# Query-key products from rounded halves, stacked in the contraction, for pairs 1 to 3

## The chip, the cores and the metric

One core of one Trainium2 chip runs the whole program. The metric is the device time of one execution in microseconds (us); less is better.

## The reference

The input x is 8 sequences of 256 tokens with 128 features; a context ctx has the same shape. Two layers follow each other, each added to its input.

```
q = layernorm(x); k = v = ctx;  8 heads of 16 features
ig, fg = gates of [q, k, v] (linear, per head and token)
F = cumsum(log_sigmoid(fg));  log_D[s,t] = F[s] - F[t] + ig[t] for t <= s, else -inf
m[s] = max_t log_D[s,t];  D = exp(log_D - m)
C = (q k^T / 4) * D
h = C v / (max(|sum_t C|, exp(-m)) + 1e-6);  per-head layernorm, * norm_w
x = x + h
x = x + shared experts (2) + top-4 of 16 routed experts (gelu, 64 wide) of layernorm(x)
```

All of it is in float32. `float32r` (F32R in the code) is a 32-bit type whose values are rounded to fewer mantissa bits; a product of two such operands is one matmul of TensorE's faster kind. The kernel keeps precision where it uses it by splitting an operand into a rounded half (`hi`) and what is left of it (`lo`).

## The kernel before

The 8 sequences are taken as 4 pairs (512 tokens each); a unit u is half the heads (4) of one sequence, so a pair has 4 units and there are 16. The first stage, the attention, runs over slots v = 0 to 15, one unit each; the second, the experts, over 36 chunks, one slot each, behind it. Each engine has its own program with its instructions written out in order (`for v in range(SLOTS)`, with i, r = divmod(v, 4)); engines meet only through semaphores. What an instruction waits for holds up all that is behind it on its engine.

In a slot, for a unit u: TensorE makes the exponents (`exponents`, L866 and L870, from rounded halves Gst, Mst and selectors), ScalarE takes their exp into D (`decay`, L619), GpSimd sets the upper triangle of D to zero (`causal`, L449), TensorE makes the query-key products into pQK (`products`, L889), VectorE multiplies them with D into C (`weigh`, L1211), TensorE multiplies C with the values (`heads`, L919 to L924), and ScalarE copies the result (`take_heads`, L626). `turn_heads` turns it back and VectorE normalizes it (`normalizers`, `centre_heads`); `finish` on GpSimd adds it to x. D and C have two buffers, pE and pQK one.

Once per pair: statistics and shift of the first layernorm on VectorE (`first_stats` L1139, `first_shift`), its scale and normalized rows on ScalarE (`first_rstd`, `first_norm`; for pair 1 on GpSimd, `second_pair_norm`), their turn on TensorE (`turn_queries`) and the scaled copy (`take_queries`, L574) into qT; the gate products (`gates`, L829 and L834), their softplus (`take_gates`), the scans (`gate_rows`, L1161 to L1181), their factors (`token_factors`, `query_factors`, `turn_rows`, `read_rows`). In slot v TensorE runs exponents(v+1), then heads(v-1), then products(v+1).

Before, products come in whole float32. keys holds the turned context twice, with every other head of 16 rows in either copy and zeros between, loaded by 8 small transfers of 16 rows per pair (`load_keys`), so that a matmul of 32 rows gives one head. A unit takes 16 matmuls, 2 heads at a time:

```
for e in range(2):
    for k in range(TILES):
        for group in range(2):
            rows = slice((2 * q + group) * 32, (2 * q + group + 1) * 32)
            last = nc.tensor.matmul(pQK[:, 2 * group + e, k, :], keys[rows, e, ...], qT[rows, i % 2, t:t + P], ...)
```

All inputs come through the queue of SyncE, in the order of its program; the constants come through that of ScalarE.

## Time and profile before

| | us |
|---|---|
| median of 3 runs | 168.05 |
| lowest, highest | 167.07, 169.76 |
| the profiled execution's own time | 166.88 |
| its span (first to last instruction) | 165.2 |

Rows of the profile come from the one profiled execution. A start is counted from the start of its span. "Idle before" is what an engine waited ahead of an instruction, with the instruction or transfer that ended the wait. PE is TensorE, PEld its weight loads, DVE VectorE, ACT ScalarE, POOL GpSimd, SP SyncE; SPq rows are transfers that it issues.

### The profile page before, as it was taken

What the parts mean: (1) busy time and instruction counts of PE and PEld (TensorE: products, weight loads), DVE (VectorE), ACT (ScalarE), POOL (GpSimd) and SP (SyncE); (2) the same over time, 40 slices, a digit from 0 to 9 for tenths busy, and PEclk for the clock granted to TensorE, in tenths of its full rate; (3) what the DMA queues carried; (4) which work ended last, traced back from release to release, by engine and by line L of the source; (5) the groups of instructions that cost most, each with busy time, mean ns of one, the idle gap of its engine ahead of it and who ended that gap; (6) DMA issues with size and microseconds to landing.
All of it is one profiled execution on the core that took longest, in us unless ns stands there. A gap on an engine that the chain in (4) does not pass through costs nothing.

```text
span 165.2 us, 3468 instructions
## 1 busy us (share of the span) xinstructions
PE 146.9 (89%) x1145; PEld 106.6 (65%) x1145; DVE 112.1 (68%) x334; ACT 108.2 (65%) x228; POOL 103.0 (62%) x106
## 2 busy tenths in 40 slices
PE   6778789899998899999969969969959999999991
PEld 2244577677767677677747646557847888887830
DVE  2569278988899979797799988632289354553701
ACT  3263828495767778796654587287988887877801
POOL 8706662222560908749999298659756897987910
PEclk9999999999999999999999999999999999999999
DMA  5978990000000000000000000000000993994202
GB/s 152 288 195 274 275 250 12 0 6 0 4 0 0 4 0 0 4 2 0 4 2 4 2 0 0 2 0 0 4 0 20 248 223 92 235 228 119 63 1 64
DMA packets 10864, 11.47 MB, mean 69 GB/s; under 512 B 1200, under 2 KB 7360, under 8 KB 10848
## 3 DMA queue, kind: packets, MB, share of 16 engines
q1 hardware_dynamic: 10608, 10.69, 25.3%
q10 hardware_dynamic: 240, 0.57, 1.2%
q8 instruction: 9, 0.15, 0.4%
q14 instruction: 7, 0.06, 0.1%
HBM read 10.14 MB, written 1.11 MB: 68 GB/s over the span
## 4 chain that ended last, share of the span: by engine, by line
PE 48%; DVE 24%; POOL 8%; issue 7%; ACT 5%; DMA 4%; ACTq 1%; DVEq 0%; POOLq 0%
PE pQK L889 4%; DMA spread<-consts 4%; DVE C L1211 3%; PE pE L1005 3%; PE pE L1006 2%; PE pE L866 2%; PE pE L1007 2%; PE pT L1033 2%; PE pT L1035 2%; PE pT L1034 2%; PE pH L1033 2%; DVE Mrow L1169 2%; DVE vw L1202 2%; PE pH L1035 2%; PE pH L1034 2%
## 5 line engine op out<-in xcount | busy, mean ns | idle before, releaser
L449 POOL TENSOR_SCALAR_AFFINE_SELECT D<-D 128x1024 f32<-128x1024 f32 x16 | 18.1, 1129 | 26.7 <-ACT D L619 26.7
L1211 DVE TENSOR_TENSOR C<-pQK,D 128x1024 f32<-128x1024 f32 x16 | 19.4, 1213 | 6.2 <-POOL D L449 3.8
L706 ACT ACTIVATE sel<-spares 128x512 fp32r<-128x512 f32 x29 | 18.2, 627 | 4.3 <-PE pH L1035 2.4
L619 ACT ACTIVATE D<-pE 128x1024 f32<-128x1024 f32 x16 | 16.3, 1016 | 6.8 <-PE pE L870 6.7
L889 PE MATMUL pQK<-qT,keys 32*128 32x128 f32 x256 | 18.6, 282 | 1.3 <-DVE C L1211 0.7
L1348 DVE TENSOR_TENSOR spares<-pQK,spares 128x512 f32<-128x512 f32 x16 | 10.9, 684 | 12.2 <-ACT spares L696 8.0
L889 PEld LDWEIGHTS pQK<-qT,keys 32*128 32x128 f32 x256 | 15.7, 186 | 4.9 <-issue 4.9
L504 POOL TENSOR_TENSOR Mst<-spares,sel 128x512 fp32r<-128x512 f32 x10 | 13.0, 1305 | 5.7 <-ACT sel L706 5.7
L504 POOL TENSOR_TENSOR Gst<-spares,sel 128x512 fp32r<-128x512 f32 x10 | 12.9, 1294 | 3.1 <-ACT sel L706 2.8
L866 PE MATMUL pE<-sel,Gst 128*128 128x256 f32 x64 | 11.8, 306 | 2.7 <-DVE Gst L1173 2.1
L866 PEld LDWEIGHTS pE<-sel,Gst 128*128 128x128 f32 x64 | 8.6, 188 | 5.2 <-DVE Gst L1173 3.6
L504 POOL TENSOR_TENSOR sel<-spares,sel 128x512 fp32r<-128x512 f32 x9 | 11.6, 1293 | 0.1
L626 ACT ACTIVATE hT<-pH 128x256 f32<-128x256 f32 x16 | 6.1, 378 | 7.7 <-PE pH L924 7.7
L1005 PE MATMUL pE<-x2hi,up_hi 128*128 128x512 f32 x24 | 10.7, 445 | 0.0
L870 PE MATMUL pE<-Mst,sel 128*128 128x256 f32 x64 | 10.3, 282 | 0.0
L650 ACT ACTIVATE x2hat<-x_sb,shift,rstd 128x128 f32<-128x128 f32 x16 | 6.8, 484 | 4.6 <-DVE shift L1279 4.6
L1348 DVE TENSOR_TENSOR spares<-pQK,keys 128x512 f32<-128x512 f32 x8 | 5.5, 690 | 6.0 <-ACT pQK L696 6.0
L1007 PE MATMUL pE<-x2hi,up_lo 128*128 128x512 f32 x24 | 9.5, 394 | 0.0
L1006 PE MATMUL pE<-x2lo,up_hi 128*128 128x512 f32 x24 | 9.5, 394 | 0.0
L870 PEld LDWEIGHTS pE<-Mst,sel 128*128 128x128 f32 x64 | 8.7, 188 | 0.0
L493 POOL TENSOR_TENSOR x2lo<-x2T,x2hi 128x512 fp32r<-128x512 f32 x4 | 5.1, 1276 | 4.8 <-ACT x2hi L662 4.8
L921 PE MATMUL pH<-qdec,state 128*128 128x128 f32 x32 | 7.8, 326 | 0.0
(201 smaller groups left out, 397.3 us busy)
## 6 DMA issues: line engine op xcount, KB each, us to landing
keys<-gate_rows_hbm SPq DMA_DIRECT2D x8, 256.0 KB, 5.5
x_sb<-x SPq DMA_DIRECT2D x4, 256.0 KB, 5.1
ctxT<-ctx_cols SPq DMA_DIRECT2D x4, 256.0 KB, 4.9
ctx_sb<-ctx_rows SPq DMA_DIRECT2D x4, 256.0 KB, 5.3
keys<-ctx_cols SPq DMA_DIRECT2D x32, 32.0 KB, 3.7
D<-gate_rows_hbm SPq DMA_DIRECT2D x4, 256.0 KB, 4.3
C<-gate_rows_hbm SPq DMA_DIRECT2D x4, 256.0 KB, 7.1
out<-spares SPq DMA_DIRECT2D x3, 256.0 KB, 5.8
```

The lines of the kernel that those rows point to most:

```text
L449: nc.gpsimd.affine_select(out=d, in_=d, pattern=[[0, UHEADS * TILES], [1, P]], compare_op=ALU.is_ge, fill=0.0, base=0, channel_multiplier= ...
L504: nc.gpsimd.tensor_tensor(gact_lo[n % 3], gact[n % 4], gact_hi[n % 3].bitcast(F32), ALU.subtract).then_inc(gact_lo_ready, 1)
L619: nc.scalar.activation(D[:, u % 2, :, :, :].rearrange("p h k s -> p (h k s)"), pE[:, :, :, :].rearrange("p h k s -> p (h k s)"), ACT.Exp). ...
L706: nc.scalar.activation(gact_hi[n % 3], gact[n % 4], ACT.Copy).then_inc(gact_hi_ready, 1)
L866: nc.tensor.matmul(pE[:, 2 * half:2 * half + 2, k, :], Gst[:, i % 2, k * P:(k + 1) * P], sel[:, r:r + 2, :], start=(k == 0), stop=False, s ...
L870: last = nc.tensor.matmul(pE[:, j, :, :], sel[:, bb * HEADS + q * UHEADS + j, :], Mst[:, i % 2, :], start=False, stop=True, skip_group_che ...
L889: last = nc.tensor.matmul(pQK[:, 2 * group + e, k, :], keys[rows, e, a + k * P:a + (k + 1) * P], qT[rows, i % 2, t:t + P], start=True, sto ...
L1005: nc.tensor.matmul(up_bank(n), up_hi[:, w], x2hi[:, t], start=True, stop=False)
L1006: nc.tensor.matmul(up_bank(n), up_hi[:, w], x2lo[:, t], start=False, stop=False)
L1007: nc.tensor.matmul(up_bank(n), up_lo[:, w], x2hi[:, t], start=False, stop=True).then_inc(up_in_psum, 1)
L1211: nc.vector.tensor_tensor(C[:, u % 2, :, :, :].rearrange(flat), pQK[:, :, :, :].rearrange(flat), D[:, u % 2, :, :, :].rearrange(flat), ALU ...
L1348: nc.vector.tensor_tensor(gact[n % 4], spread_bank(n), other, ALU.mult).then_inc(gact_ready, 1)
```

## The change

Pair 0 keeps its whole float32 products. For pairs 1 to 3 the turned context and the scaled queries are each split into a rounded half and a rest, on ScalarE and GpSimd. SyncE writes each half twice to HBM, in the order hi, lo, hi, lo for keys and hi, hi, lo, lo for queries. GpSimd issues transfers that read them back as stacks: the 128 partitions of key_stack hold 32 rows of two heads by 4 halves; query_stack has the same rows, with the queries of the one head in the first 64 partitions of one block of columns, those of the other in the last 64 of another, and zeros elsewhere. One matmul of 128 rows and 256 columns then adds all four products of halves for two heads; a unit takes 4.

For this, loads, statistics, normalized rows, the turn and the copy of the queries and the gate products of pair 1 move to other slots; the second copies of buffers of the second stage go into rooms that the first no longer uses. The diff, without its unchanged lines, without new semaphores, buffers of the second stage and comments:

```
-keys = sb("keys", [P, 2, NT * P])
-spares = sb("spares", [P, 12 * PTOK])
+x2hi = sb("x2hi", [P, NT * P], F32R)
+x2lo = sb("x2lo", [P, NT * P], F32R)
+key_hi, key_lo = x2hi[:, 2 * PTOK:3 * PTOK], x2hi[:, 3 * PTOK:4 * PTOK]
+query_hi, query_lo = x2lo[:, 2 * PTOK:3 * PTOK], x2lo[:, 3 * PTOK:4 * PTOK]
+key_stack = sb("key_stack", [P, 2, GROUPS, PTOK], F32R)
+query_room = sb("query_room", [P, 16 * PTOK], F32R)
...
-    def load_ctx(i):
-        t = slice(i * PTILES, (i + 1) * PTILES)
+    def load_ctx_cols(i):
...
-        sp.dma_start(ctx_sb[:, t, :], cr[i]).then_inc(ctx_loaded[i], 16)
-    def load_keys(i):
-        sp.wait_ge(keys_zeroed, min(i, 1) + 1)
-        cols = slice(i * PTOK, (i + 1) * PTOK)
+    def load_ctx_rows(i):
+        sp.dma_start(ctx_sb[:, i * PTILES:(i + 1) * PTILES, :], cr[i]).then_inc(ctx_loaded[i], 16)
+    def load_keys():
+        sp.wait_ge(keys_zeroed, 1)
...
-            sp.dma_start(keys[rows, head % 2, cols], ctx_cols[rows, cols]).then_inc(keys_loaded[i], 16)
+            sp.dma_start(keys[rows, head % 2, :], ctx_cols[rows, 0:PTOK]).then_inc(keys_loaded, 16)
+    def write_queries(i):
+        sp.wait_ge(query_hi_ready, i)
+        sp.dma_start(halves_hbm[1, i][:, 0:2, :], twice(query_hi)).then_inc(queries_out[i - 1], 16)
+        sp.wait_ge(query_lo_ready, i)
+        sp.dma_start(halves_hbm[1, i][:, 2:4, :], twice(query_lo)).then_inc(queries_out[i - 1], 16)
+    def write_keys(i):
+        sp.wait_ge(key_hi_ready, i)
+        sp.dma_start(halves_hbm[0, i][:, 0:3:2, :], twice(key_hi)).then_inc(keys_out[i - 1], 16)
+        sp.wait_ge(key_lo_ready, i)
+        sp.dma_start(halves_hbm[0, i][:, 1:4:2, :], twice(key_lo)).then_inc(keys_out[i - 1], 16)
+    def twice(half):
+        return half.bitcast(F32).unsqueeze(1).to_broadcast([P, 2, PTOK])
...
-    load_ctx(0)
+    load_ctx_cols(0)
+    load_ctx_rows(0)
...
-    load_keys(0)
-    load_ctx(1)
-    load_keys(1)
+    load_ctx_cols(1)
+    load_keys()
+    write_keys(1)
+    load_x(2)
+    load_ctx_rows(1)
+    write_queries(1)
+    load_ctx_cols(2)
+    load_x(3)
+    load_ctx_rows(2)
+    load_ctx_cols(3)
...
+    load_ctx_rows(3)
...
-        load_x(i)
-        load_ctx(i)
-        load_keys(i)
+        write_keys(i)
+        write_queries(i)
...
     def store(g, tiles):
...
+    def low_queries(i):
+        pool.wait_ge(query_hi_ready, i)
+        if i >= 2:
+            pool.wait_ge(queries_out[i - 2], 32)
+        nc.gpsimd.tensor_tensor(query_lo[:, :], qT[:, i % 2, :], query_hi[:, :].bitcast(F32),
+                                ALU.subtract).then_inc(query_lo_ready, 1)
+    def low_keys(i):
+        pool.wait_ge(key_hi_ready, i)
+        if i >= 2:
+            pool.wait_ge(keys_out[i - 2], 32)
+        nc.gpsimd.tensor_tensor(key_lo[:, :], ctxT[:, i * PTOK:(i + 1) * PTOK], key_hi[:, :].bitcast(F32),
+                                ALU.subtract).then_inc(key_lo_ready, 1)
+    def stack_queries(i):
+        pool.wait_ge(queries_out[i - 1], 32)
+        pool.wait_ge(stacks_zeroed, 2)
+        if i >= 3:
+            pool.wait_ge(QK_in_psum, 4 * (i - 1))
+        for a in range(2):
+            nc.gpsimd.dma_start(query_stack[i % 2][64 * a:64 * a + 64, :, a, :],
+                                halves_hbm[1, i].rearrange("(g a d) x t -> a (d x) g t", a=2, d=HD)[a]
+                                ).then_inc(queries_stacked[i - 1], 16)
+    def stack_keys(i):
+        pool.wait_ge(keys_out[i - 1], 32)
+        if i >= 3:
+            pool.wait_ge(QK_in_psum, 4 * (i - 1))
+        nc.gpsimd.dma_start(key_stack[:, i % 2, :, :],
+                            halves_hbm[0, i].rearrange("(g r) x t -> (r x) g t", r=2 * HD)
+                            ).then_inc(keys_stacked[i - 1], 16)
+    def first_key_halves():
+        pool.wait_ge(ctxT_loaded[1], 16)
+        nc.gpsimd.tensor_copy(key_hi, ctxT[:, PTOK:2 * PTOK]).then_inc(key_hi_ready, 1)
+        low_keys(1)
     def second_pair_norm():
...
-        for k in range(PTILES):
+        for k in range(PTILES // 2):
...
-        last.then_inc(xhat_ready, 1)
+        last.then_inc(xhat_half, 1)
...
     def causal(u):
...
-    nc.gpsimd.memset(keys[:, :, 0:PTOK], 0.0).then_inc(keys_zeroed, 1)
+    nc.gpsimd.memset(keys[:, :, :], 0.0).then_inc(keys_zeroed, 1)
...
-    nc.gpsimd.memset(keys[:, :, PTOK:], 0.0).then_inc(keys_zeroed, 1)
+    nc.gpsimd.memset(query_stack[1].bitcast(F32), 0.0)
...
+    first_key_halves()
...
+    low_queries(1)
...
-    values(1)
+    stack_keys(1)
+    nc.gpsimd.memset(query_stack[0][:, 3:4, :, :].bitcast(F32), 0.0).then_inc(stacks_zeroed, 1)
...
+        if r == 1 and 1 <= i and i + 1 < PAIRS:
+            stack_queries(i + 1)
...
+            stack_queries(1)
+            values(1)
+        if v == 1:
+            low_keys(2)
+        if v == 2:
+            stack_keys(2)
+        if v == 5:
+            low_keys(3)
+        if v == 8:
+            stack_keys(3)
+        if r == 3 and i + 2 < PAIRS:
+            low_queries(i + 2)
+        if v == 2:
...
     def take_queries(i):
...
+        if i == 2:
+            act_e.wait_ge(QK_in_psum, 4)
...
-            act_e.wait_ge(QK_in_psum, 4 * (i - 1))
...
+    def high_queries(i):
+        if i >= 2:
+            act_e.wait_ge(queries_out[i - 2], 32)
+        nc.scalar.activation(query_hi[:, :], pS[:, :], ACT.Copy, scale=HD ** -0.5).then_inc(query_hi_ready, 1)
+    def high_keys(i):
+        act_e.wait_ge(ctxT_loaded[i], 16)
+        if i >= 2:
+            act_e.wait_ge(keys_out[i - 2], 32)
+        nc.scalar.activation(key_hi[:, :], ctxT[:, i * PTOK:(i + 1) * PTOK], ACT.Copy).then_inc(key_hi_ready, 1)
...
     def take_gates(i):
...
+    first_rstd(1)
...
-    first_rstd(1)
+    first_norm(1)
...
+    take_queries(1)
+    high_queries(1)
+    decay(0)
...
-    decay(0)
...
-    take_queries(1)
+    first_rstd(2)
...
-        if r == 1 and i + 1 < PAIRS:
+        if r == 3 and i + 2 < PAIRS:
+            take_queries(i + 2)
+            high_queries(i + 2)
+        if r == (1 if i else 0) and i + 1 < PAIRS:
...
-        if r == 0 and 1 <= i and i + 1 < PAIRS:
-            take_queries(i + 1)
-        if r == 3 and i + 2 < PAIRS:
-            first_norm(i + 2)
+        if v == 1:
+            first_norm(2)
+            high_keys(2)
+        if v == 4:
+            first_norm(3)
+        if v == 5:
+            high_keys(3)
...
-        if r == 1 and i + 2 < PAIRS:
-            first_rstd(i + 2)
+        if v == 2:
+            first_rstd(3)
...
-        if i == 0:
-            pe.wait_ge(xhat_half, 1)
-        if i >= 2:
-            pe.wait_ge(rows_read, i)
+        if i < 2:
+            pe.wait_ge(xhat_half, i + 1)
+        else:
+            pe.wait_ge(gate_steps, GATE_STEPS * (i - 1) + G_STEP)
...
+            pe.wait_ge(query_hi_ready, i)
+        if i >= 2:
+            pe.wait_ge(rows_read, i)
...
+        if 1 <= i and i + 1 < PAIRS:
+            pe.wait_ge(query_hi_ready, i + 1)
...
-        pe.wait_ge(qT_ready, i + 1)
-        pe.wait_ge(keys_loaded[i], 16 * HEADS)
...
-        for e in range(2):
-            for k in range(TILES):
-                for group in range(2):
-                    rows = slice((2 * q + group) * 32, (2 * q + group + 1) * 32)
+        if i == 0:
+            pe.wait_ge(qT_ready, i + 1)
+            pe.wait_ge(keys_loaded, 16 * HEADS)
+            for e in range(2):
+                for k in range(TILES):
+                    for group in range(2):
+                        rows = slice((2 * q + group) * 32, (2 * q + group + 1) * 32)
+                        t = (bb * TILES + k) * P
+                        last = nc.tensor.matmul(pQK[:, 2 * group + e, k, :], keys[rows, e, a + k * P:a + (k + 1) * P],
+                                                qT[rows, i % 2, t:t + P], start=True, stop=True,
+                                                skip_group_check=True)
+        else:
+            pe.wait_ge(queries_stacked[i - 1], 32)
+            pe.wait_ge(keys_stacked[i - 1], 16)
+            for group in range(2):
+                g = 2 * q + group
+                for k in range(TILES):
...
-                    last = nc.tensor.matmul(pQK[:, 2 * group + e, k, :], keys[rows, e, a + k * P:a + (k + 1) * P],
-                                            qT[rows, i % 2, t:t + P], start=True, stop=True,
-                                            skip_group_check=True)
+                    last = nc.tensor.matmul(pQK[:, 2 * group:2 * group + 2, k, :],
+                                            key_stack[:, i % 2, g, t:t + P],
+                                            query_stack[i % 2][:, g, :, t:t + P],
+                                            start=True, stop=True, skip_group_check=True)
...
+    turn_queries(1)
...
-    turn_queries(1)
+    gates(1)
...
-        if r == 0 and 1 <= i and i + 1 < PAIRS:
-            turn_queries(i + 1)
...
-        if r == 1 and i + 1 < PAIRS:
+        if r == 1 and 1 <= i and i + 1 < PAIRS:
...
+        if r == 2 and i + 2 < PAIRS:
+            turn_queries(i + 2)
...
+    nc.vector.memset(query_stack[0][:, 0:3, :, :].bitcast(F32), 0.0).then_inc(stacks_zeroed, 1)
...
+    first_stats(1)
...
+    first_shift(1)
...
-    first_stats(1)
...
+    first_stats(2)
...
-        if r == 2 and i + 2 < PAIRS:
-            first_shift(i + 2)
+        if v == 0:
+            first_shift(2)
+        if v == 3:
+            first_shift(3)
...
-        if r == 0 and i + 2 < PAIRS:
-            first_stats(i + 2)
+        if v == 1:
+            first_stats(3)
...
```

## Rows read from the trace of the kernel before

**Rows 1.** page, part 1: busy us, share, instructions
```profile
PE 146.9 (89%) x1145; PEld 106.6 (65%) x1145; DVE 112.1 (68%) x334; ACT 108.2 (65%) x228; POOL 103.0 (62%) x106
```

**Rows 2.** by stage: PE, PEld, DVE, ACT, POOL busy; granted clock; DMA share; GB/s
```profile
28.30:46.00 17.70, 16.96 (x202) 12.78 (x201) 15.84 (x42) 12.08 (x27) 6.02 (x7) 1.00 0.01 2
46.00:65.00 19.00, 17.64 (x208) 13.37 (x207) 17.44 (x43) 13.68 (x34) 9.22 (x12) 1.00 0.00 1
65.00:80.00 15.00, 14.59 (x160) 11.35 (x159) 12.60 (x35) 11.05 (x28) 11.33 (x12) 1.00 0.01 3
80.00:97.60 17.60, 14.62 (x152) 9.93 (x150) 16.19 (x57) 10.73 (x26) 13.54 (x17) 1.00 0.01 2
```

**Rows 3.** waits, 65 to 90 us: us in total, times, longest
```profile
DVE Gst L1173 <- ACT Gst L598: 0.8, 1, 0.8
DVE C L1211 <- POOL D L449: 0.6, 1, 0.6
```

**Rows 4.** the same, 37.3 to 65 us
```profile
POOL D L449 <- ACT D L619: 15.7, 5, 4.7
...
DVE C L1211 <- PE pQK L889: 0.9, 2, 0.5
...
DVE nrm L1230 <- PE pT L937: 0.7, 2, 0.3
```

**Rows 5.** timeline of TensorE: start, us, line; [idle before]
```profile
23.89 0.64 PE L829 MATMUL pS<-ctxT,gwc 128*32 128x256 f32 x8
24.34 0.61 PE L834 MATMUL pS<-qT,gwq 128*32 128x256 f32 x8
...
34.24 1.16 PE L889 MATMUL pQK<-qT,keys 32*128 32x128 f32 x16
...
36.15 0.73 PE L866 MATMUL pE<-sel,Gst 128*128 128x256 f32 x4
36.71 0.64 PE L870 MATMUL pE<-Mst,sel 128*128 128x256 f32 x4
```

**Rows 6.** timeline of VectorE
```profile
14.23 0.68 DVE L1169 TENSOR_TENSOR_SCAN Mrow<-Grow 40x256 f32<-40x256 f32 x1
...
19.73 1.23 DVE L1211 TENSOR_TENSOR C<-pQK,D 128x1024 f32<-128x1024 f32 x1 [3.18 <-POOL D L449]
...
23.40 0.86 DVE L1139 BATCH_NORM_STATS2 st<-x_sb 128x6 f32<-128x128 f32 x4
...
27.13 1.22 DVE L1211 TENSOR_TENSOR C<-pQK,D 128x1024 f32<-128x1024 f32 x1 [0.68 <-PE pQK L889]
...
29.56 1.42 DVE L1169 TENSOR_TENSOR_SCAN Mrow<-Grow 40x256 f32<-40x256 f32 x1
...
37.34 1.22 DVE L1211 TENSOR_TENSOR C<-pQK,D 128x1024 f32<-128x1024 f32 x1
```

**Rows 7.** timeline of ScalarE
```profile
14.95 0.42 ACT L600 ACTIVATE Mst<-Mrow 40x256 fp32r<-40x256 f32 x1 [0.30 <-DVE Mrow L1169]
...
18.64 0.58 ACT L574 ACTIVATE qT<-pS 128x512 f32<-128x512 f32 x1
```

**Rows 8.** timeline of GpSimd
```profile
3.82 2.68 POOL L514 MEMSET keys<- 128x3072 f32 x1
...
34.72 1.09 POOL L449 TENSOR_SCALAR_AFFINE_SELECT D<-D 128x1024 f32<-128x1024 f32 x1 [4.27 <-ACT D L619]
```

**Rows 9.** groups by line: busy us, mean ns
```profile
L493 POOL TENSOR_TENSOR x2lo<-x2T,x2hi 128x512 fp32r<-128x512 f32 x4 | 5.1, 1276 | 4.8 <-ACT x2hi L662 4.8
```

**Rows 10.** busy by window, as in rows 2
```profile
15.00:17.00 2.00, 1.20 (x8) 1.00 (x8) 1.49 (x4) 0.77 (x2) 2.00 (x3) 1.00 0.97 365
...
16.00:25.00 9.00, 7.34 (x75) 5.69 (x73) 4.96 (x16) 4.63 (x7) 5.84 (x6) 1.00 0.95 265
142.00:150.00 8.00, 8.00 (x38) 6.52 (x37) 3.71 (x6) 6.02 (x11) 7.14 (x7) 1.00 1.07 245
```

**Rows 11.** timeline of SyncE's queue
```profile
7.38 0.42 SPq L368 DMA_DIRECT2D ctxT<-ctx_cols  x1
```

More of the change, by code:

```diff
@@ L27 @@
 VW = 32
+GROUPS = HEADS // 2
 ROWS = 2 * HEADS
@@ L188, in spread_bank @@
             return pQK[:, 2 * (n % 2):2 * (n % 2) + 2, :, :].rearrange("p h k s -> p (h k s)")
-        keys_flat = keys[:, :, :].rearrange("p e t -> p (e t)")
+        query_stack = [query_room[:, k * 8 * PTOK:(k + 1) * 8 * PTOK].rearrange("p (g a t) -> p g a t", g=GROUPS, a=2)
+                       for k in range(2)]
+        stack_flat = key_stack[:, :, :, :].bitcast(F32).rearrange("p e g t -> p (e g t)")
         D_flat = D[:, :, :, :, :].rearrange("p u h k s -> p (u h k s)")
```

39 lines of the change are left out of this document (25 added, 14 removed).

## The prediction

> **What bounds the kernel now.** I read the page first, then the busy times by stage, the waits, and the timeline of each engine. The page gives TensorE 89% of the span and every other engine 62 to 68% [rows 1]. That mean hides stages. From 28.3 to 65 us TensorE is busy 34.6 of 36.7 us at the full granted clock (1.00, so 2.4 GHz), and VectorE 33.3 of 36.7: both are nearly full. From 65 to 80 us TensorE is still at 14.6 of 15, then it falls to 14.6 of 17.6, while GpSimd rises to 13.5 [rows 2]. Behind 65 us VectorE waits for ScalarE's rounding (0.8 us) and for GpSimd's masks (0.6 us), and not for the products [rows 3]. So a shorter product acts up to about 65 us. What it is worth there is read from the waits between 37.3 and 65 us: VectorE waits for the products 0.9 us and for the head transposes behind them 0.7 us, and for nothing else that is worth a row [rows 4]. Take TensorE down as far as you like, and VectorE gives back 1.6 us. GpSimd waits 15.7 us in the same stretch for the exponentials; that slack is where new work can hide, as long as it does not make the engine wait.
>
> **The products.** One unit is 16 matmuls of 128 columns, 1.16 us from first start to last end. The new form is 4 matmuls of 256 columns with 128 weights rows, the shape and type of the four of line 870, 0.64 us; line 866, the other such four, takes 0.73 [rows 5]. That is 0.4 to 0.5 us less of TensorE in each of 12 units, 5 to 6 us in all. On the path it is only the 1.6 us just worked out; in the stage after 65 us other engines set the time and I count nothing there.
>
> **Work moved to the front.** The statistics of pair 2 (0.9 us, with aggregation about 1.25) leave slot 0 and go ahead of the first weigh, where VectorE is idle 3.18 us waiting for the mask; those of pair 3 go from slot 4 to slot 1 [rows 6]. The gate products of pair 1 (23.89 to 24.95, 1.0 us) leave slot 1 and go behind the first exponents [rows 5]. With the rounded queries of pair 1 ready near 16 us (before, the unsplit ones were taken at 18.64, and the engine was free from 15.37 [rows 7]), mask and C of slot 0 come about 1.2 us earlier. C of unit 2 (27.13) waited 0.68 for products that stood behind those gate products; it comes 1.4 to 1.6 earlier, since pair 3's statistics now lie ahead of it and take back part of slot 0's gain. From there to C of unit 4 (37.34 before [rows 6]) VectorE works through the scans almost without a pause, so that one comes at 35.7, 1.6 us earlier. Pair 3's statistics, gone from behind unit 4, give 1.25 more after it. If nothing else happened: 1.6 + 1.6 + 1.25 = 4.5 us gained.
>
> **New work on the engines.** ScalarE: three roundings of queries and two of keys at 0.58 us (the row of the queries' copy, same shape) [rows 7]; 2.9 us spread over nine slots in which it is busy 72% of the time [rows 2]: nothing. VectorE: a memset of 3072 columns, behind its constants and before the first x has landed: nothing. GpSimd: the memset grows from 3072 columns (2.68 us) to 4096, 3.6 us, done at 7.4 just before the context rows it waits for anyway [rows 8]. Six subtractions of the type and shape of line 493, 1.28 us each [rows 9], go into its idle time, but not for free. The scan of line 1169 takes 0.68 us alone and 1.42 us where a mask of GpSimd runs beside it [rows 6]. The two SBUF operands of VectorE and a reading GpSimd instruction get in each other's way, up to the length of the GpSimd instruction. Four subtractions lie in the stretch where VectorE is full; between 0 and 1.2 us each, I take 0.3: 1.2 us lost.
>
> The Trainium skill (SBUF — State Buffer, "Who interferes with whom") says that a VectorE instruction with two SBUF inputs contends with a GpSimd instruction that reads SBUF, and the later one blocks until the first finishes. By that rule, the scan's row agrees (1.42 against 0.68).
>
> **The transfers.** Per pair the change writes 512 KB four times and reads 2048 KB back, in place of 256 KB of keys. In the first 40 us this meets the rest of the input. I count from 16 us, when the first rounded queries are ready and the queue of SyncE has only just got past its wait for them. In that queue: queries of pair 1, 1024 KB; five context and x loads, 1280 KB; up and down, 1152 KB; keys of pair 2, 1024 KB. In GpSimd's queue: both stacks of pair 1, 2048 KB. Together 6528 KB, 6.7 MB. The rates in the trace are 265 GB/s over 16 to 25 us at 95% of the engines' time, 365 in the best 2 us, and 245 for loads of the 2 KB rows of the gates [rows 10]. So all of it is through after 18.3 to 27.3 us, between 34.3 and 43.3; at 285, between the mixed and the best row and nearer to the mixed one, 39.4. The last to land are the keys of pair 2, since they are issued last (their low half needs ScalarE's slot 1, about 28 us) and since the two queues share the engines. I put their end at 39.5.
>
> Now the wait. In slot 2 GpSimd issues the key stack of pair 2 and waits first for these writes. Queued behind it on GpSimd are a memset of 1024 columns (0.9, a third of the row of 3072) and the mask of unit 4, which ran at 34.72 [rows 8]. For that mask waits VectorE, and behind VectorE heads and products on TensorE. A transfer issued by GpSimd is not in the trace; SyncE's takes 0.42 us [rows 11], and the longest instruction of GpSimd in the rows takes 2.68 [rows 8]. Between these I take 0.8, since issuing is nearer to SyncE's row than to a pass over 3072 columns. So the mask ends at 39.5 + 0.8 + 0.9 + 1.1 = 42.3 and C of unit 4 starts at 42.4, 5.1 us later than 37.34. The stacks of pair 1 are read by then, so the products add nothing.
>
> The Trainium skill (DMA: Bandwidth & Descriptors, "Issuing engines are not separate DMA queues") says that transfers issued from different engines run on the same 16 DMA engines and interleave. By it GpSimd's reads delay the writes it then waits for, as I have it. Its page gives 358 GB/s as the limit of one core on HBM; by that figure the volume takes an estimated 18.7 us and the wait ends near 35.5.
>
> **Later waits.** Pair 2's queries are written in slots 3 and 4 and waited for at the head of slot 5; the mask behind that has 3.5 us or so of idle time ahead of it, as masks in this stage do (4.27 at unit 4) [rows 8]: 0 to 1.5 us, I take 0. From slot 7 on the queues hold nothing else: 0.
>
> **The sum.** 5.1 (the mask of unit 4) - 1.6 (VectorE's waits for TensorE) - 1.25 (statistics) + 1.2 (port) = +3.45 us. VectorE is full from 37 us on, so what is lost at unit 4 is won back only by these terms; the stages behind 65 us should start 3.5 us later and keep their length. The profiled execution took 166.88 us, its span 165.2 and 1.7 around it; it lies 1.2 us under the median of the runs, 168.05. On the median the sum gives 171.5.
>
> **The rivals.**
> 1. *The transfers are through in time.* The point is 32.5 us: if the keys of pair 2 are written before it, the mask of unit 4 is not late (ending at 35.5). For it: DMA reached 365 GB/s for a while [rows 10], and SyncE's queue may get through first if GpSimd's own transfers are slow to start. Against: even at 365 the volume ends at 34.3. Time: 4.5 - 1.2 = 3.3 us faster, 164.7; without the port's cost 163.5.
> 2. *A cost and a gain that cancel.* The wait ends near 36 to 37. Then C of unit 4 starts 2 us late, and the sum is 2 - 2.85 + 1.2, 168.5.
> 3. *More than the forecast.* Rates of 245, so that C of unit 4 is 9 us late; in 9 us without work TensorE's granted clock may drop from 2.4 to 1.2 GHz (the stages shown are all at 1.00 [rows 2]), and the wait in slot 5 adds 1.5. Time 176 to 177.
> 4. *Products no shorter.* The 256 streamed columns come from two strided halves. Should four cost 1.16 as the sixteen did, only the 1.6 us of VectorE's waits are lost: 173 with the forecast's wait.
>
> The skill's rule of the clock (TensorE: Matmul & The Clock Gate, "Part 1") is that an idle TensorE goes to 1.2 GHz; it speaks for the third.
>
> **Chances.** Forecast 0.38, rival 1 0.30, rival 2 0.17, rival 3 0.12, rival 4 0.03. A change within 2% (164.7 to 171.4) is about what a measurement of this kernel can tell from none. Rival 1 lies half under that bound; a third of the forecast, spread by the rate, lies under its upper one. So faster 0.20, same 0.36, slower 0.44. The range takes in the fast end of rival 1 and most of rival 3: 163 to 176. Cases of both signs hold much of the chance; the forecast's own range is 169 to 174.
>
> **What the profile after would show.** Products: four matmuls of some 0.64 us in units 4 to 15. The mask of unit 4 preceded on GpSimd by an idle time of 5 to 9 us that a transfer ended, and one of VectorE before C of unit 4. DMA share near full without a break from 16 to 39 us. VectorE without waits for TensorE from there to 65 us, and longer scans or copies where a subtraction runs. I am wrong if GpSimd reaches the mask of unit 4 before 34 us, if VectorE turns out to wait for the stacks instead, or if the stage after 65 us changes its length by over 1 us.

## The result

| | runs | median us | lowest to highest | profiled execution: time, span, granted clock |
|---|---|---|---|---|
| before | 4 | 168.81 | 167.07 to 169.76 | 166.88, 165.2, 1.00 |
| after | 4 | 181.49 | 179.81 to 181.92 | 181.58, 179.6, 0.943 |

The ratio after to before is 1.077 (95% interval 1.064 to 1.090): slower. The medians differ by 12.7 us where 3.45 was forecast, and 181.49 lies above the top of the range. Some executions of most kernels here take one to three per cent longer than the others of the same kernel, mostly at a lower granted clock; a ratio compares the faster executions of both kernels.

The page of the changed kernel, parts 1 to 3, answers to [rows 1].

```profile
PE 149.6 (83%) x999; PEld 106.2 (59%) x999; DVE 120.0 (67%) x336; ACT 111.5 (62%) x235; POOL 120.0 (67%) x121
...
PEclk9996969995699996699999999999999999999999
DMA  5947689999579916891000000000000397697012
...
DMA packets 16575, 23.25 MB, mean 129 GB/s; under 512 B 1152, under 2 KB 7312, under 8 KB 16560
```

TensorE's busy share fell from 89% to 83% since the span grew: in microseconds it was busy 149.6 against 146.9, although the products are shorter. The row PEclk has slices at 0.5 and 0.6 of the clock where every stage of before shown here had 1.00 [rows 2]. Now the busy time by window (columns as in [rows 2]); the second fence is from the same kernel, over the backlog of transfers.

```profile
19.70:30.00 10.30, 9.04 (x81) 7.18 (x78) 7.05 (x17) 6.43 (x15) 7.23 (x9) 0.83 1.02 283
30.00:45.00 15.00, 9.27 (x86) 6.88 (x86) 8.60 (x18) 7.28 (x17) 2.87 (x2) 0.87 1.22 272
45.00:60.00 15.00, 12.85 (x120) 9.28 (x120) 11.30 (x20) 9.02 (x20) 10.99 (x12) 0.90 0.84 185
60.00:75.00 15.00, 11.91 (x82) 8.77 (x83) 12.13 (x29) 7.30 (x19) 10.10 (x12) 0.78 0.56 178
```

```profile
18.70:46.10 27.40, 20.33 (x182) 15.66 (x183) 17.13 (x44) 14.72 (x32) 11.08 (x12) 0.85 1.07 264
```

From 30 to 45 us every engine has room at the same time and DMA has none: that is where the kernel stands. The waits from 30 to 50 us (us in total, times, longest) say for what.

```profile
POOL key_stack L513 <- DMA halves_hbm<-x2hi: 12.1, 1, 12.1
ACT D L738 <- PE pE L1003: 7.5, 1, 7.5
DVE qdec L1332 <- PE pS L985: 6.2, 1, 6.2
PEld pQK L1031 <- issue: 5.6, 1, 5.6
PE pQK L1031 <- issue: 5.4, 1, 5.4
DVE C L1355 <- POOL D L536: 2.5, 1, 2.5
```

The timelines of TensorE, GpSimd, SyncE's queue and VectorE put them in order (start, us, line; idle before in brackets):

```profile
36.71 0.43 PE L1067 MATMUL pH<-C,vx 128*32 128x128 f32 x8
42.54 1.20 PE L1031 MATMUL pQK<-query_room,key_stack 128*128 128x256 f32 x4 [5.41 <-issue]
...
54.31 0.74 PE L1031 MATMUL pQK<-query_room,key_stack 128*128 128x256 f32 x4
```

```profile
32.56 1.47 POOL L536 TENSOR_SCALAR_AFFINE_SELECT D<-D 128x1024 f32<-128x1024 f32 x1
46.10 0.80 POOL L513 DMA_DIRECT2D key_stack<-halves_hbm  x1 [12.07 <-DMA halves_hbm<-x2hi]
46.89 0.97 POOL L629 MEMSET gateT<- 128x1024 f32 x1
47.79 1.11 POOL L536 TENSOR_SCALAR_AFFINE_SELECT D<-D 128x1024 f32<-128x1024 f32 x1
```

```profile
31.11 0.52 SPq L410 DMA_DIRECT2D halves_hbm<-x2hi  x1
32.62 0.57 SPq L412 DMA_DIRECT2D halves_hbm<-x2hi  x1
```

```profile
48.99 1.23 DVE L1355 TENSOR_TENSOR C<-pQK,D 128x1024 f32<-128x1024 f32 x1 [2.51 <-POOL D L536]
```

The keys of pair 2 are issued for writing at 31.11 and 32.62, behind the weights and context in the same DMA engines, and have landed at 46.10. GpSimd stands in front of them all that time, with the memset and the mask of unit 4 behind it. That was forecast. Not forecast: TensorE stands too, from 37.1 to 42.54, since the stacks of pair 1 are not read either. A wait on several semaphores in TensorE's own queue shows as "issue" here; the experiments (e12 below) show that it is the stacks.

C of units 0, 4 and 15 (VectorE's line that weighs the products) splits every run into a front, a first part, the rest of the attention and a tail. These are the starts in the profiled execution of each kernel:

| kernel | C 0 | C 4 | C 15 | C 4 to C 15 | span | granted clock |
|---|---|---|---|---|---|---|
| before | 19.73 | 37.34 | 89.31 | 51.97 | 165.2 | 1.00 |
| after | 21.15 | 48.99 | 103.70 | 54.71 | 179.6 | 0.943 |
| products alone (e7) | 19.46 | 38.19 | 88.57 | 50.38 | 164.9 | 0.979 |
| order alone (e6) | 20.61 | 37.77 | 89.22 | 51.45 | 165.1 | 0.979 |
| order and products (e5) | 19.56 | 36.72 | 87.39 | 50.67 | 163.3 | 0.996 |
| with splitting (e4) | 21.07 | 40.00 | 93.54 | 53.54 | 169.4 | 0.960 |
| all, transfers late (e3) | 23.09 | 42.88 | 95.15 | 52.27 | 171.6 | 0.950 |
| all, keys late (e1) | 20.74 | 45.61 | 100.16 | 54.55 | 176.6 | 0.932 |
| all, weights late (e2) | 22.39 | 46.25 | 98.77 | 52.52 | 174.7 | 0.927 |

Behind C of unit 15 both kernels of the comparison take 75.9 us. So of the 14.4 us between the two spans, 11.65 are there when unit 4 starts, 2.74 come between it and unit 15, and none behind it. These 2.74 come early: C of unit 10 starts at 65.03 before and at 79.68 after, 14.65 later, and from there on nothing is added.

### The profile page after: what moved, and what is told of

It is laid out like the page before. It is cut to its first block, busy times and chain, and to the rows that moved or that the text cites. A ratio compares the mean times of both kernels' runs of the same rounds, so it can differ in the third digit from the quotient of the medians.

```text
span 179.6 us, 3204 instructions
## 1 busy us (share of the span) xinstructions
PE 149.6 (83%) x999; PEld 106.2 (59%) x999; DVE 120.0 (67%) x336; ACT 111.5 (62%) x235; POOL 120.0 (67%) x121
## 4 chain that ended last, share of the span: by engine, by line
PE 36%; DVE 19%; POOL 17%; DMA 11%; ACT 7%; issue 6%; SPq 1%; DVEq 0%; ACTq 0%; POOLq 0%
DMA halves_hbm<-x2hi 7%; DMA ctxT<-ctx_cols 4%; DVE C L1355 4%; POOL x2hi L494 3%; POOL D L536 3%; PE pE L1148 2%; PE pE L1150 2%; PE pE L1149 2%; PE pT L1176 2%; PE pT L1178 2%; PE pT L1177 2%; PE pH L1176 2%; PE pH L1177 2%; PE pH L1178 2%; POOL xhat L528 2%
## 5 line engine op out<-in xcount | busy, mean ns | idle before, releaser
L536 POOL TENSOR_SCALAR_AFFINE_SELECT D<-D 128x1024 f32<-128x1024 f32 x16 | 18.7, 1166 | 8.7 <-ACT D L738 8.7
L825 ACT ACTIVATE sel<-ctx_sb 128x512 fp32r<-128x512 f32 x29 | 18.2, 627 | 4.3 <-PE pH L1178 2.4
L1492 DVE TENSOR_TENSOR ctx_sb<-pQK,ctxT 128x512 f32<-128x512 f32 x16 | 10.9, 684 | 11.8 <-ACT ctxT L815 6.5
L591 POOL TENSOR_TENSOR Mst<-ctx_sb,sel 128x512 fp32r<-128x512 f32 x10 | 13.0, 1302 | 5.7 <-ACT sel L825 5.7
L1031 PE MATMUL pQK<-query_room,key_stack 128*128 128x256 f32 x48 | 9.8, 331 | 8.1 <-issue 5.4
L591 POOL TENSOR_TENSOR Gst<-ctx_sb,sel 128x512 fp32r<-128x512 f32 x10 | 13.0, 1295 | 3.1 <-ACT sel L825 2.8
L999 PE MATMUL pE<-sel,Gst 128*128 128x256 f32 x64 | 12.7, 326 | 2.3 <-DVE Gst L1317 2.3
L1031 PEld LDWEIGHTS pQK<-query_room,key_stack 128*128 128x128 f32 x48 | 7.2, 210 | 11.1 <-issue 6.8
L591 POOL TENSOR_TENSOR sel<-ctx_sb,sel 128x512 fp32r<-128x512 f32 x9 | 11.6, 1293 | 0.1
L513 POOL DMA_DIRECT2D key_stack<-halves_hbm x3 | 2.6, 877 | 12.1 <-DMA halves_hbm<-x2hi 12.1
L1042 PE MATMUL pH<-vw,ctx_sb 128*128 128x256 f32 x16 | 6.8, 515 | 4.3 <-DVE vw L1346 4.3
L1492 DVE TENSOR_TENSOR ctx_sb<-pQK,key_stack 128x512 f32<-128x512 f32 x8 | 5.5, 691 | 6.0 <-ACT pQK L815 6.0
```

What stands on the lines that cost most here:

```text
L536: nc.gpsimd.affine_select(out=d, in_=d, pattern=[[0, UHEADS * TILES], [1, P]], compare_op=ALU.is_ge, fill=0.0, base=0, channel_multiplier= ...
L591: nc.gpsimd.tensor_tensor(gact_lo[n % 3], gact[n % 4], gact_hi[n % 3].bitcast(F32), ALU.subtract).then_inc(gact_lo_ready, 1)
L825: nc.scalar.activation(gact_hi[n % 3], gact[n % 4], ACT.Copy).then_inc(gact_hi_ready, 1)
L999: nc.tensor.matmul(pE[:, 2 * half:2 * half + 2, k, :], Gst[:, i % 2, k * P:(k + 1) * P], sel[:, r:r + 2, :], start=(k == 0), stop=False, s ...
L1031: last = nc.tensor.matmul(pQK[:, 2 * group:2 * group + 2, k, :], key_stack[:, i % 2, g, t:t + P], query_stack[i % 2][:, g, :, t:t + P], st ...
L1492: nc.vector.tensor_tensor(gact[n % 4], spread_bank(n), other, ALU.mult).then_inc(gact_ready, 1)
```

## The experiments

Each was timed beside the kernel before; ratios are to that, with 95% intervals. 1% is about 1.7 us. Expectations are in us, so the median of each run is given too. Diffs are cut to their core.

**Where the transfers cost.** Three kernels keep all of the change and move only when a transfer is asked for.

```diff
 e1_keys_late
-                if v == 2:
-                    stack_keys(2)
                 if v == 5:
+                    stack_keys(2)
                     low_keys(3)
```

> The key stack of pair 2 is issued, and its writes waited for, in slot 5 instead of slot 2, behind the masks of units 4, 5 and 6. The theory, that the backlog of transfers holds the kernel twice: the mask of unit 4 no longer waits, but TensorE still waits for the stacks of pair 1 until about 42.5 us as in the changed kernel, so C of unit 4 starts near 44 instead of 49 and the whole takes 5 us less, 176. The rival, that GpSimd's wait is the whole loss: C of unit 4 near 36 and 169 to 170.

```diff
 e2_weights_late
-            sp.dma_start(up_sb[:, :], up_w).then_inc(weights_loaded, 16)
-            sp.dma_start(down_sb[:, :, :], down_w).then_inc(weights_loaded, 16)
...
                 write_keys(i)
                 write_queries(i)
+                if i == 2:
+                    (both loads)
```

> The two loads of expert weights (1152 KB) move behind the writes of pair 2, out of the backlog. Theory: at 245 GB/s that is 4.8 us less ahead of the writes that GpSimd waits for; C of unit 4 at 44 to 45, 177. Rival, that the loss lies in latencies or in GpSimd's own transfers and not in the volume: same as the changed kernel, 181.

e3_both_late has both edits.

> Both edits. Theory: the stacks of pair 1 land about 4 us earlier than 42.5 and nothing else holds unit 4; C of unit 4 near 40, 172 to 173, still slower than before. Rival, GpSimd's wait alone: no better than the first of these kernels.

Measured: e1 1.067 (1.061 to 1.073), 178.3 us; e2 1.056 (1.051 to 1.061), 176.7; e3 1.033 (1.023 to 1.042), 173.8; against 1.077 of the change. e2 came as expected; e1 is 2.3 us over what was expected, with C of unit 4 at 45.61 and not 44; e3 is 0.8 over, with C of unit 4 at 42.88 and not 40. In e1 GpSimd's hold is gone and TensorE's stays:

```profile
37.37 1.09 POOL L536 TENSOR_SCALAR_AFFINE_SELECT D<-D 128x1024 f32<-128x1024 f32 x1 [2.92 <-ACT D L737]
```

```profile
41.76 1.19 PE L1030 MATMUL pQK<-query_room,key_stack 128*128 128x256 f32 x4 [5.08 <-issue]
```

In e2 both holds are there and shorter: GpSimd waits 8.1 us instead of 12.1, TensorE 1.75 instead of 5.41. In e3 the stacks of pair 1 come with less ahead of them. TensorE's wait is 1.05 us, and the products run in 0.71 us instead of 1.20:

```profile
40.22 0.71 PE L1031 MATMUL pQK<-query_room,key_stack 128*128 128x256 f32 x4 [1.05 <-issue]
```

So the loads of the weights and GpSimd's early request for the keys of pair 2, neither of which anyone needs before unit 8, cost the change 1.077 - 1.033 = 4.4%, some 7.4 us, by holding up the work of unit 4. One edit alone gives 1.0% or 2.1%, since it leaves the other hold.

**Without transfers.** e4_no_transfers splits as the change does, but writes and reads nothing back and multiplies zeros (the query-key products of pairs 1 to 3 are left out of the result).

```diff
 e4_no_transfers
-            write_keys(1)
-            write_queries(1)
...
-                    pe.wait_ge(queries_stacked[i - 1], 32)
-                    pe.wait_ge(keys_stacked[i - 1], 16)
+                    pe.wait_ge(stacks_zeroed, 2)
```

> No half is written to HBM and no stack is read back; the products of pairs 1 to 3 have their new form but run on zeros, so the output of pairs 1 to 3 lacks its attention scores. Splitting, moved work and everything else stay. Theory, that the transfers and the waits for them are the whole loss: the gain of the moved work and shorter products less the cost of the shared port, 164 to 166, with the granted clock at 1.00 from 20 us on. Rival, that splitting on GpSimd and the new order cost much themselves (VectorE's two-input instructions were lengthened in pair 2): 169 or more.

e12_keys_late_unwaited is e1 with all transfers. The products of pairs 1 to 3 read a constant tile in place of `key_stack` and `query_stack`, and those of pair 1 do not wait for the stacks (so the query-key products of pairs 1 to 3 are left out here too).

> Like e1_keys_late, with every half written and read back as there, but TensorE's products of pairs 1 to 3 are taken from a constant tile, and those of pair 1 don't wait for the stacks (so the query-key products are not the reference's). It tells the wait apart from the traffic. If the wait of TensorE at unit 4 (36.2 to 41.76 us in e1_keys_late) is the cost, C of unit 4 comes back from 45.6 to about 40, as in e4_no_transfers, and the time goes from 178.3 to 171 to 173. If the traffic itself slows the engines, or other work at unit 4 waits for the transfers too, C of unit 4 stays over 43 and the time over 175.

Measured: e4 1.019 (1.012 to 1.026), 170.6 us; e12 1.052 (1.045 to 1.058), 175.8. e4 missed the 164 to 166 of its theory and fell to the rival: transfers are not the whole loss, and the clock is not at 1.00 without them (0.95 from 40 to 60 us, 0.84 from 60 to 75). In e12 C of unit 4 is back at 41.35, as the theory of the wait had it, but the kernel gains only 1.5% on e1. GpSimd, for one thing, now meets the next transfer, the queries of pair 2:

```profile
48.24 1.26 POOL L505 DMA_DIRECT2D query_room<-halves_hbm  x2 [4.67 <-DMA halves_hbm<-x2lo]
49.48 1.12 POOL L538 TENSOR_SCALAR_AFFINE_SELECT D<-D 128x1024 f32<-128x1024 f32 x1
```

```profile
50.69 1.23 DVE L1357 TENSOR_TENSOR C<-pQK,D 128x1024 f32<-128x1024 f32 x1 [2.71 <-issue]
```

From C of unit 4 to this C of unit 6 it takes 9.3 us, against 7.0 in e4 (40.00 to 47.00). In e1 the same stretch takes 7.94 us; the time lost in the first hold had probably given these writes time to land. Taking one wait away exposed the next: what I had expected (171 to 173) was missed at 175.8, for that reason at least.

**The parts without transfers.** e5 is e4 without splitting; e6 the new order with the old products; e7 the old kernel with four matmuls on zeros for pairs 1 to 3; e8 the same with each issued twice. (In e5, e7 and e8 the products of pairs 1 to 3 are left out of the result.)

> As the kernel without transfers, and without the splitting too: no rounding on ScalarE, no subtraction on GpSimd. The products of pairs 1 to 3 run in their new form on zeros, so the output lacks their scores. The kernel without transfers took 170.6 against 166.7. If splitting costs that (GpSimd's subtractions at the front ahead of pair 1's normalized rows, TensorE's wait for the rounded queries, ports), this comes to 165 to 166; if the new order or the granted clock costs it, it stays at 169 or more.

> The new order of loads, statistics, norms, turns and gate products with the whole float32 products of before for all pairs, no splitting and no transfers of halves. If the moved work is a gain as forecast (2.85 us by the forecast's terms), 164; if it is none, 167; if it costs, more. Against the kernel with the short products in the same order it tells what the short products give: 1.6 us by the forecast's term; nothing, or less than nothing, if a less busy TensorE runs at a lower clock.

> The kernel before, in its own order, with nothing changed but the form of the products of pairs 1 to 3: 4 matmuls of 128 rows and 256 columns per unit, on zeros, so their scores are left out. By the term of the forecast 1.6 us faster, 165. If the full TensorE were the bound, 5 us faster, 162. If the clock falls in the gaps that open, no gain or a loss, 167 and a mean clock under 1.

> The same with every new product issued twice, so that TensorE is as busy as before (about 1.1 us a unit). If the clock is what the short form loses, this one keeps 1.00 and is as fast as or faster than with products once; if the clock plays no part, it is as the kernel before, 167, and slower than with products once.

```diff
 e7_products_alone, in products(u)
+                    last = nc.tensor.matmul(pQK[:, 2 * group:2 * group + 2, k, :],
+                                            query_stack[..][:, g, 0, t:t + P],
+                                            query_stack[..][:, g, :, t:t + P], ...)
```

Measured: e5 0.997 (0.992 to 1.001), e6 1.004 (0.999 to 1.008), e7 0.994 (0.990 to 0.997), e8 1.001 (0.996 to 1.006). The medians of all ten runs are 169.0, 169.0, 165.9 and 167.9 us, against 167.1 for before. The 0.997 of e5 rests on its four runs at 0.979 of the clock or more; the other six took 168.9 to 169.3 at 0.956 to 0.964. So e5 and e6 are "same" by their faster runs and come down to a lower clock far more often than before. The short products are worth 0.65%, 1.1 us, and issued twice they are worth nothing; so TensorE's share of the path in this stretch is real and small. The clock does not decide between these two: e7 is faster than e8, though its runs have 0.967 to 0.990 of the clock and those of e8 0.984 to 1.000. The order alone gains nothing.

**What splitting costs.** e4 against e5 is 2.3%, 3.8 us. Four kernels ask where. e9_front_e4 is e4 with GpSimd's layer norm of pair 1 ahead of the key halves; e13 is e4 without GpSimd's six subtractions; e14 is e4 with the queries rounded from their SBUF copy, so that TensorE doesn't wait for a second read of the PSUM bank.

> Like e4_no_transfers (no halves are written or read back, the products of pairs 1 to 3 are taken from zeros), but GpSimd does the layer norm of pair 1 ahead of that pair's key halves. It tells what of the 3.8 us that splitting costs lies in the front. If it is GpSimd's front, C of unit 0 comes back from 21.07 to about 19.6 to 20 and the time from 170.6 to 168 to 169.5. If the splitting costs later (TensorE waiting for rounded queries, ops beside GpSimd's subtractions taking longer), C of unit 0 may come back, but the time stays at 170 to 171.

```diff
 e13_no_subtractions
-                nc.gpsimd.tensor_tensor(query_lo[:, :], qT[:, i % 2, :], query_hi...)
+                nc.gpsimd.memset(query_lo[:, 0:1].bitcast(F32), 0.0)
 (and the same for key_lo)
```

> Like e4_no_transfers (1.019 of before), without GpSimd's six subtractions that make the rounded remainders (each replaced by a memset of one column; products still of zeros). ScalarE still rounds the queries from PSUM, and TensorE waits for that. If VectorE and GpSimd getting in each other's way, or GpSimd being late, is what splitting costs, the time goes to that of e5_order_and_products, 0.997 of before. If TensorE's wait for the rounded queries is it, it stays over 1.012.

```diff
 e14_queries_from_sbuf
-                nc.scalar.activation(query_hi[:, :], pS[:, :], ...)
+                act_e.wait_ge(qT_ready, i + 1)
+                nc.scalar.activation(query_hi[:, :], qT[:, i % 2, :], ACT.Copy)
 (and TensorE's waits for query_hi_ready go)
```

> Like e4_no_transfers, with all subtractions, but ScalarE rounds the queries from their copy in SBUF, so TensorE no longer waits for the rounded queries before it writes that PSUM bank again (1.1 us at 38.0 in e4_no_transfers, and the same in each of pairs 2 and 3). If that wait is what splitting costs, 0.997 to 1.005 of before; if the subtractions are, it stays over 1.012.

Measured: e9 1.015 (1.009 to 1.021), 169.8 us; e13 1.020 (1.013 to 1.027), 171.0. For e14 no ratio was formed, as its runs lay apart; their median is 171.9. Neither e9 nor e13 is told apart from e4's 1.019, but the intervals leave room for some 1.7 us either way. e14 was expected at 1.005 or less if TensorE's wait is the cost; one of its four runs came near that and three lie 3.4 us or more above the median of before. The runs with the granted clock of each:

| kernel | time at granted clock, each timed run |
|---|---|
| before | 166.6 at 1.000; 167.1 at 0.985; 168.0 at 0.988; 168.4 at 0.976; 169.5 at 0.979; 169.9 at 0.980 |
| e5 | 165.3 at 0.996; 166.7 and 166.9 at 0.986; 167.3 at 0.979; 168.9 to 169.3 at 0.956 to 0.964 |
| e4 | 169.6 and 169.8 at 0.980; 171.4 at 0.960; 174.5 at 0.948 |
| e9 | 169.3 at 0.968; 169.4 at 0.990; 170.2 at 0.958; 171.9 at 0.965 |
| e13 | 170.3 to 171.2 at 0.955 to 0.960; 172.5 at 0.946 |
| e14 | 168.1 at 0.976; 171.6 to 172.7 at 0.947 to 0.949 |

(Of before and e5 a few of the runs.) The mean clock does not fix the time: before took 168.4 at 0.976 and 169.9 at 0.980, e9 the same 169.3 to 169.4 at 0.968 and 0.990. So comparing single runs at a like clock does not divide the cost, and e14's one fast run does not show that TensorE's wait is it. The traces say more. The wait in e4's trace, and the wait at the same place in e5, which does not split:

```profile
38.02 0.68 PE L965 MATMUL pS<-erow,spread 40*128 40x128 f32 x4 [1.08 <-ACT x2lo L669]
```

```profile
34.74 0.68 PE L951 MATMUL pS<-erow,spread 40*128 40x128 f32 x4 [0.73 <-ACT qT L655]
```

TensorE waits there for ScalarE's copy of the queries anyway; the second, rounded read adds 0.35 us (at the same place for pair 3 the wait is 0.19, at 56.69). The times from one C to a later one, in the profiled executions, show where the rest is:

| from C to C | before | e5 | e4 | e13 | e3 | e15 |
|---|---|---|---|---|---|---|
| 3 to 4 | 4.62 | 4.97 | 5.45 | 5.66 | 5.46 | 5.67 |
| 6 to 7 | 5.62 | 6.08 | 7.48 | 7.00 | 7.48 | 7.48 |
| 8 to 10 | 8.58 | 7.15 | 9.66 | 8.61 | 8.14 | 8.15 |

Between units 6 and 7 e4, e3 and e15 each take 1.4 us more than e5, and e13 0.9. GpSimd in e4 waits there for ScalarE's rounded keys of pair 3 and subtracts, and comes to the mask of unit 7 only behind four more instructions; VectorE waits for it:

```profile
48.14 1.74 POOL L485 TENSOR_TENSOR x2hi<-ctxT,x2hi 128x512 fp32r<-128x512 f32 x1 [1.68 <-ACT x2hi L676]
...
53.30 1.09 POOL L527 TENSOR_SCALAR_AFFINE_SELECT D<-D 128x1024 f32<-128x1024 f32 x1
```

```profile
54.48 1.22 DVE L1337 TENSOR_TENSOR C<-pQK,D 128x1024 f32<-128x1024 f32 x1 [0.89 <-issue]
```

These four and the mask now run beside VectorE's gate rows, whose two-input instructions get longer, without the subtractions too. In e5 the four are done by 46.6 us. The same instruction in e5, then e4, then e13:

```profile
49.17 0.42 DVE L1292 TENSOR_TENSOR FM<-Mrow,nF 40x256 f32<-40x256 f32 x1
```

```profile
52.03 0.84 DVE L1306 TENSOR_TENSOR FM<-Mrow,nF 40x256 f32<-40x256 f32 x1
```

```profile
51.73 1.20 DVE L1304 TENSOR_TENSOR FM<-Mrow,nF 40x256 f32<-40x256 f32 x1
```

So about 1.4 of the 3.8 us lie where GpSimd waits for ScalarE's halves and its later work is shifted onto VectorE's. No experiment took that wait away. In the row 8 to 10, e4 has TensorE at 0.50 of the clock from 60 to 63 us and e5 at 1.00; that part varies from kernel to kernel, and what it costs as a rule is open.

**Forms that might be better.** e10 is e3 with e9's edit, e15 is e3 with e14's. e11 is the kernel before in its own order, with the new products for pairs 2 and 3 alone: keys split at slots 2 and 6, queries at slots 4 and 8, stacks asked for at slots 4 to 10.

> Like e3_both_late (the key stack of pair 2 asked for at slot 5, the weights loaded behind the writes of pair 2; 173.8 us), with GpSimd's layer norm of pair 1 ahead of the key halves. It computes all that the changed kernel does. If the 1.5 us that unit 0 is late is kept to the end: 172 to 173. If the stacks of pair 1 now come later because their keys are split later, unit 4 waits longer and the gain is lost: 173.5 to 175.

> Like e3_both_late (1.033 of before; it computes all that the changed kernel does), with the queries rounded from SBUF as in e14_queries_from_sbuf. If TensorE's wait for the rounded queries matters beside the transfers too, 1.01 to 1.02; if the transfers have slack neither side of it, 1.03. Below 1.0 would need the transfers to cost nothing, and no theory expects it.

> The kernel before in its own order, with the new products for pairs 2 and 3 alone: their halves are split at slots 2 to 8, written, and read back from slot 4 on, under work that has nothing to do with them; pair 1 keeps the whole products. It computes all that the reference does. If the loss of the changed kernel lies at the start (traffic in the first 46 us, the hold at unit 4), nothing is late here, and the time is that of before less two thirds of the 1.1 us that shorter products gave, plus 1 to 2 us for the splitting: 166 to 169. If splitting and stacking cost wherever they stand, 170 or more.

Measured: e10 1.054 (1.046 to 1.061), 176.7 us; e15 1.024 (1.015 to 1.033), 172.2; e11 1.100 (1.094 to 1.106), 183.9. e15 is the best complete form, not told apart from e3, and 4 us slower than before. Its edit is not seen to help: from C of unit 0 to C of unit 15 its trace takes 72.48 us and that of e3 72.06, and its lead lies ahead of unit 0 (C at 20.99 against 23.09), where e3 had TensorE at 0.57 of the clock from 12 to 20 us and e15 at 1.00. e10 lies above both its expectations. It is worse than e3 by another queue: x of pair 3 is issued by SyncE behind its waits for the halves, and these came later, so VectorE's statistics wait for it ahead of C of unit 2 (34.27, e3 31.73):

```profile
33.06 0.87 DVE L1283 BATCH_NORM_STATS2 st<-x_sb 128x6 f32<-128x128 f32 x4 [4.25 <-DMA x_sb<-x]
```

e11 missed its expectation by about 15 us and is the most telling miss. Its transfers meet none of the inputs, and still (GpSimd, SyncE's queue, TensorE, and DMA by window, columns as above):

```profile
42.47 1.01 POOL L503 DMA_DIRECT2D key_stack<-halves_hbm  x1 [0.85 <-DMA halves_hbm<-x2hi]
...
52.72 1.27 POOL L496 DMA_DIRECT2D query_room<-halves_hbm  x2 [0.49 <-DMA halves_hbm<-x2lo]
```

```profile
44.83 0.37 SPq L405 DMA_DIRECT2D halves_hbm<-x2lo  x1
```

```profile
60.36 1.19 PE L999 MATMUL pQK<-query_room,key_stack 128*128 128x256 f32 x4 [3.67 <-issue]
...
86.98 1.19 PE L999 MATMUL pQK<-query_room,key_stack 128*128 128x256 f32 x4 [5.12 <-DMA query_room<-halves_hbm]
```

```profile
44.80:60.40 15.60, 10.78 (x121) 7.63 (x113) 11.52 (x25) 10.43 (x26) 12.55 (x16) 0.87 0.92 233
```

The low queries are issued for writing at 44.83; GpSimd gets to the read at 52.72; the products start at 60.36, 15.5 us later than the write was issued. In that time DMA moved 3.6 MB (15.6 us at 233 GB/s) at 92% of its engines' time, all but a trace of it halves. It was not even: 342 GB/s to 50.65 us, then 33 until 52.20 while GpSimd had not yet come to its read, then 164 from 54 on, with the reads. A pair's own transfers, 2 MB written and 2 MB read, are some 18 us at such a rate, and four units of before take 19 to 20 (C of units 4, 8 and 12 at 37.34, 56.45 and 76.41). The lead of two to three slots that I gave them was too short, and TensorE stood at unit 8 (3.67 us behind the heads) and unit 12 (5.12), each time followed by work at the lower clock (1.19 us for four matmuls). No input load is to blame there: the round trip of the change is enough by itself. Its volume is one part and GpSimd's late turn another, and no run tells them apart.

## Why the prediction was wrong

The four terms of its sum, with the measured ones from ratios (times 167 us):

| term | forecast | measured | from |
|---|---|---|---|
| shorter products | -1.6 | -1.1 | e7 |
| new order (1.6 at unit 4, 1.25 after it) | -2.85 | +0.5 | e5 less e7 |
| splitting (port) | +1.2 | +3.8 | e4 less e5 |
| transfers (6.7 from unit 4 at 35.7 to 42.4) | +6.7 | +9.6 | after less e4 |
| sum | +3.45 | +12.8 | |

The direction and the largest term's mechanism held; three terms were off by about 3 us each, all to the same side. The measured terms are differences of ratios whose intervals are 0.3 to 1.3% wide on either side, so the second can be off by 1 us, the third by 1.4 and the last by 2.5. The second and the third rest on e5's four faster runs.

**The new order: failed.** The prediction put C of unit 0 1.2 us earlier because the queries of pair 1 would be ready near 16. They were ready at 18.6 in after and C of unit 0 came at 21.15, 1.4 later. In e5 ScalarE takes them at 16.31, and still C of unit 0 comes only 0.17 us earlier than before and C of unit 4 0.62, where 1.2 and 1.6 were expected; e6 shows 0.5 of the 1.25 behind unit 4 (51.45 against 51.97). The mask waits for the exponentials of unit 0, and these for TensorE's exponents, ahead of which the new order puts two things. One is the turn of pair 1, which in after waits 0.39 us for GpSimd's layer norm. The other is a later start of the first products: SyncE now loads their keys behind the context columns of pair 1, and TensorE waits for them (before, then e5):

```profile
11.05 1.16 PE L889 MATMUL pQK<-qT,keys 32*128 32x128 f32 x16 [0.49 <-DMA keys<-ctx_cols]
```

```profile
12.77 1.16 PE L990 MATMUL pQK<-qT,x2hat 32*128 32x128 f32 x16 [2.35 <-DMA x2hat<-ctx_cols]
```

In e5 the exponents run at 16.03, where before had them at 15.50. In after, e4 and e6 it is worse, since the warm-up matmuls behind that wait run at 1.2 GHz (granted clock 0.50 from 14 to 16 us in each of them, 1.00 in e5):

```profile
13.86 1.98 PE L1179 MATMUL pE<-D 128*128 128x512 f32 x4
...
16.03 0.71 PE L968 MATMUL pE<-sel,Gst 128*128 128x256 f32 x4
```

```profile
13.30 3.63 PE L1193 MATMUL pE<-D 128*128 128x512 f32 x4
...
17.18 0.72 PE L982 MATMUL pE<-sel,Gst 128*128 128x256 f32 x4
```

The first fence is e5, the second e4: the same four matmuls, 1.98 against 3.63 us. I had looked at what was moved off VectorE, which had idle time there, and not at what was moved ahead of the exponents on TensorE and ahead of the keys on SyncE.

**The products: held.** Four matmuls take 0.74 us in after (0.64 to 0.73 forecast). The gain read from VectorE's waits, 1.6, is what C 4 to C 15 shows in e7 (51.97 - 50.38), at a clock below 1.00 in parts; of the total 1.1 (0.5 to 1.7) arrived. Rival 4 is out.

**Splitting: 1.2 forecast, 3.8 measured.** The price was for GpSimd and VectorE in each other's way. Pairs of long instructions are there, as 1.86 us for a weighing of values in after, beside a GpSimd transfer issue and mask:

```profile
54.60 1.86 DVE L1346 TENSOR_TENSOR vw<-vx,tokq 128x256 f32<-128x256 f32 x1
```

They agree with the rule of the Trainium skill (SBUF — State Buffer, "Who interferes with whom"). Whether the six subtractions cost the 1.2 us is not shown: without them the ratio is 1.020 against 1.019, but that is exact to some 1.7 us only, and in the profiled executions e13 reaches C of unit 4 1.4 us before e4. What the prediction put at nothing is the waiting for the halves: ScalarE's roundings were "spread over nine slots", and the subtractions were to go into GpSimd's idle time. Between units 6 and 7 GpSimd's wait of 1.68 us for ScalarE, with what stands behind it, takes 1.4 us; between units 3 and 4 TensorE's longer wait takes 0.35. Where the rest of the 3.8 lies, with the lower clock as one candidate, stays open.

**Transfers: mechanism right, size short.** The rate was well placed: 264 GB/s over 18.7 to 46.1 us, and 272 to 283 in the two windows, against 285 taken and 245 as a bound. The volume was 7.2 MB (27.4 us at 264) where 6.7 were counted; the 0.5 more is the high half of pair 2's queries, which SyncE issued at 38.78, with the keys still under way. And the count began at 16 us, while the queue of SyncE passed its wait for the queries only at 18.66. 18.7 + 27.4 = 46.1 instead of 39.5. Issue (0.80), memset (0.97) and mask (1.11) were as priced. The estimate from the Trainium skill's 358 GB/s (DMA: Bandwidth & Descriptors, "Specifications") put the end at 35.5; the measurement is 10.6 us later. And "the stacks of pair 1 are read by then, so the products add nothing" was wrong: they landed at 42.5, and this second hold alone (e1) puts C of unit 4 at 45.61.

**Later waits.** Taken at 0: at the head of slot 5 GpSimd waited 2.64 us for the queries of pair 2 in after, and 4.67 in e12, with the mask late behind it. That "the stages behind 65 us" keep their length held: C of unit 10, which starts there in before, is 14.65 us late, and the end 14.4. Between units 4 and 10, where the sum wins 1.65 us back from the late start, 3.0 more were lost.

**The clock.** It stood in rival 3 only, at 0.12 with the wait. The windows of after have 0.78 to 0.90 of the clock from 19.7 to 75 us. Rival 3 as a whole was what happened, and its price, 176 to 177, was still too low, since its terms for the order and for splitting were the forecast's and it had one hold where there are two.

## What to carry to other kernels

A transfer that one engine waits for in its own instruction stream is as late as everything that was put in the DMA engines ahead of it; so order transfers by when each is needed, and count the whole round trip (write, wait, issue, read: 15 us here with no input load beside it) against the slots of lead. When steps are moved ahead on several engines and queues, follow the chain to the first mask or weigh on each of them, not only on the one that is relieved. And where an engine is off the path (ScalarE), ask who waits for what it now makes and what stands behind that wait.
